# Reordering the hand-over between two stages: gate matrix turned earlier, first gate product ahead of the batch norm, GpSimd's last subtractions held, one pair of norms in another bank

### What is the reference?

```python
xn = layernorm(x)                                  # x: 16 x 256 x 128
out = x + attention(xn) + ffn(xn)
# attention: 16 heads of 8; k and v from a latent of 32
scores = einsum("bihd,bjhd->bhij", q, k) * SCALE
attention = softmax(scores) @ v @ Wo + bo
# ffn: product keys
q = (xn @ Wq + bq).reshape(B, S, 8, 32)
q = (q - q.mean((0, 1, 2))) / sqrt(q.var((0, 1, 2)) + eps) * gamma + beta   # over all tokens and heads
s0, s1 = l2norm(q[..., :16]) @ l2norm(k0).T, l2norm(q[..., 16:]) @ l2norm(k1).T
# the top 4 of each are combined into 16 experts, softmax weights w
out = einsum("bshko,bshk->bso", up[idx], gelu(down[idx] . xn) * w)
```

### Which lines change?

The transposition of the gates' matrix goes from behind the mean's product to ahead of the last chunk's projections, into the other bank, and ScalarE copies it ahead of the last features. The first gate product leaves slot 0 and stands ahead of the mean's product. The last chunk's v rows are copied after the scale, not before it. GpSimd's subtractions for the last chunk wait for the scale, and ScalarE's second parts of that chunk come two slots later. The keys' product goes from slot 3 to slot 0, its use from slot 4 to slot 1. The norms of chunks 2 and 3 are written to the other bank, and wait for the keys' matrix in place of VectorE's clamp of the first pair.

```diff
@@ -155,7 +155,7 @@
         psQ, psK, psV = SJ[:, 0:512], SJ[:, 512:1024], SI[1][:, 0:512]
         psW = psQ
         psF = [SI[0][:, 0:512], SI[0][:, 512:1024], psM]
-        psN = psO
+        psN = [psO[:, 0:P], psM[:, 0:P], psO[:, 2 * P:3 * P], psO[:, 3 * P:4 * P]]
         psG = [SJ[:, 0:512], SJ[:, 512:1024]]
         FILTER = 2
 
@@ -342,12 +342,12 @@
                 if c == 4:
                     act.wait_ge(s["kn2"], 1)
                     A(keys_n[:, :, 1], keys_n[:, :, 0], ACT.Sqrt).then_inc(s["kn3"], 1)
+            act.wait_ge(s["dT"], 1)
+            A(downT[:, :], psX[0][:, 0:E], ACT.Copy).then_inc(s["downT"], 1)
             features(NC - 1, 0)
             features(NC - 1, 1)
             first_part(NC - 1, 0)
             first_part(NC - 1, 1)
-            act.wait_ge(s["dT"], 1)
-            A(downT[:, :], psX[1][:, 0:E], ACT.Copy).then_inc(s["downT"], 1)
             act.wait_ge(s["bc"], 1)
             A(bnv[:, 6:7], bnv[:, 5:6], ACT.Sqrt).then_inc(s["bd"], 1)
 
@@ -362,7 +362,7 @@
                         act.wait_ge(s["n2"], c - 1)
                     A(sq[c % 2], fqT[:, :, c * CH:(c + 1) * CH], ACT.Square,
                       bias=bnv[:, 8:9], scale=bnv[:, 7:8]).then_inc(s["sq"], 1)
-                    if c == 0:
+                    if c == 2:
                         second_part(NC - 1, 0)
                         second_part(NC - 1, 1)
                     act.wait_ge(s["g"], c + 1)
@@ -500,13 +500,16 @@
                 project_f(c)
                 turn_x(c + 1)
                 project_v(c)
+            pe.wait_ge(s["w2"], NW2)
+            mm(psX[0][:, 0:E], down_sb[:, :], ident, start=True, stop=True).then_inc(s["dT"], 1)
             pe.wait_ge(s["xnT"], NC)
             project_f(NC - 1)
             project_qk(NC - 1)
             project_v(NC - 1)
+            pe.wait_ge(s["q_ev"], NC)
+            mm(psG[0], downT[:, :], xnT[:, 0:CH], start=True, stop=True).then_inc(s["g"], 1)
+            pe.wait_ge(s["downT"], 1)
             bn_mean()
-            pe.wait_ge(s["w2"], NW2)
-            mm(psX[1][:, 0:E], down_sb[:, :], ident, start=True, stop=True).then_inc(s["dT"], 1)
 
             def si(n):
 
@@ -517,7 +520,6 @@
                     pe.wait_ge(s["f_ev"], 2 * NC)
                 elif n == 1:
                     pe.wait_ge(s["v_ev"], NC)
-                    pe.wait_ge(s["downT"], 1)
                 else:
                     pe.wait_ge(s["mx"], n - 1)
                 for t in range(BT):
@@ -530,13 +532,15 @@
             def norms(c):
 
                 pe.wait_ge(s["sq"], c + 1)
-                if c >= 2 and c % 2 == 0:
-                    pe.wait_ge(s["n2c"], c // 2)
+                if c == 2:
+                    pe.wait_ge(s["kblk"], 1)
+                elif c >= 4 and c % 2 == 0:
+                    pe.wait_ge(s["n2c"], 1 if c == 4 else c // 2)
 
                 for r in range(2):
                     at = C_GRP + 120 - G * (c % 2) - 8 * r
                     for j in range(TC):
-                        last = mm(psN[32 * j:32 * j + 32, (c // 2) * P:(c // 2 + 1) * P], cst[:, at:at + 32],
+                        last = mm(psN[c // 2][32 * j:32 * j + 32, :], cst[:, at:at + 32],
                                   sq[c % 2][:, r, j * P:(j + 1) * P], start=(c % 2 + r == 0), stop=(c % 2 + r == 2),
                                   tile_position=(0, 32 * j), skip_group_check=True)
                 last.then_inc(s["n2"], 1)
@@ -550,7 +554,7 @@
 
                     pe.wait_ge(s["n2s"], 1)
                     for t in range(NC // 2):
-                        last = turn(psN[:, t * P:(t + 1) * P], rn_t[:, t * P:(t + 1) * P], ident)
+                        last = turn(psO[:, t * P:(t + 1) * P], rn_t[:, t * P:(t + 1) * P], ident)
                     last.then_inc(s["rnT"], 1)
                 n = slot - LAG
                 if 0 <= n < NPAIR * B:
@@ -597,15 +601,13 @@
                 if FILTER <= slot < FILTER + NC:
                     norms(slot - FILTER)
                 c = slot
-                if c < NC:
+                if 1 <= c < NC:
                     if c >= 2:
                         pe.wait_ge(s["g_ev"], c - 1)
                     else:
-                        pe.wait_ge(s["q_ev"], NC)
                         pe.wait_ge(s["k_ev"], NC)
-                        pe.wait_ge(s["downT"], 1)
                     mm(psG[c % 2], downT[:, :], xnT[:, c * CH:(c + 1) * CH], start=True, stop=True).then_inc(s["g"], 1)
-                if slot == 3:
+                if slot == 0:
                     pe.wait_ge(s["krep"], 1)
                     mm(psM[:, 0:NK], keys_rep[:, :, :, :].rearrange("k h a d -> k (h a d)"), cst[0:NK, 0:NK],
                        start=True, stop=True).then_inc(s["kmm"], 1)
@@ -797,13 +799,13 @@
             bn_shift()
             k_ev(NC - 1)
             bn_deviation()
+            bn_scale()
             v_rows(NC - 1)
-            bn_scale()
 
             def inverse_squares(i):
 
                 dve.wait_ge(s["n2"], 2 * i + 2)
-                V.tensor_scalar(rn_t[:, i * P:(i + 1) * P], psN[:, i * P:(i + 1) * P], NORM_EPS ** 2, None, ALU.max)\
+                V.tensor_scalar(rn_t[:, i * P:(i + 1) * P], psN[i], NORM_EPS ** 2, None, ALU.max)\
                     .then_inc(s["n2c"], 1)
                 dve.wait_ge(s["n2c"], i + 1)
                 V.reciprocal(rn_t[:, i * P:(i + 1) * P], rn_t[:, i * P:(i + 1) * P]).then_inc(s["n2r"], 1)
@@ -840,7 +842,7 @@
                                     rden[:, :].rearrange("p (c u) -> p c u", u=2).unsqueeze(3).to_broadcast([P, BT * H // 2, 2, DH]),
                                     ALU.mult).then_inc(s["on"], 1)
                 b = slot // 8 - 1
-                if slot == 4:
+                if slot == 1:
 
                     dve.wait_ge(s["kmm"], 1)
                     V.tensor_tensor(kblk[:, :, :], psM[:, 0:NK].unsqueeze(1).to_broadcast([P, 8, NK]),
@@ -851,7 +853,7 @@
                     dve.wait_ge(s["rnT"], 1)
                     for i in range(NC // 2):
                         last = V.tensor_copy(rn[:, 2 * TC * i:2 * TC * (i + 1), :].rearrange("p (c t) g -> p t c g", t=TC),
-                                             psN[:, i * P:(i + 1) * P].rearrange("p (t c g) -> p t c g", t=TC, g=G))
+                                             psO[:, i * P:(i + 1) * P].rearrange("p (t c g) -> p t c g", t=TC, g=G))
                     last.then_inc(s["rn"], 1)
                 if k in (2, 3) and 0 <= b < B:
 
@@ -916,6 +918,8 @@
             V.memset(top4[:, :, TOP:8], NEG).then_inc(s["pad"], 1)
 
             def residues(c):
+                if c == NC - 1:
+                    pool.wait_ge(s["bn"], 1)
                 for t, nm in enumerate(("q", "k")):
                     pool.wait_ge(s["hi_" + nm], c + 1)
                     if c >= 1:
```

### Where does the old version spend its time?

The page is one execution under the profiler, slowest core; times in us unless marked ns, Lnnn a source line. Parts: engine busy times, 40 slices in busy tenths (PEclk is TensorE's granted clock), DMA queues, the critical chain, the costliest instruction groups (busy, mean ns, idle before and its releaser), DMA issues.

```text
span 375.7 us, 9660 instructions
## 1 busy us (share of the span) xinstructions
PE 327.1 (87%) x3080; PEld 175.1 (47%) x3080; DVE 329.2 (88%) x1407; ACT 254.1 (68%) x388; POOL 255.1 (68%) x544
## 2 busy tenths in 40 slices
PE   3999897976998898989898989898998989898874
PEld 2455553342354454544454545454454544454443
DVE  6599988789779999999999999999999999998561
ACT  3699967867566757667666676766757667667761
POOL 6388876706656777685867767677777675857870
PEclk9999996996599999999999999999999999999999
DMA  4664676029140403242141505050403130000100
GB/s 133 180 182 134 182 177 165 7 58 100 26 77 17 72 26 77 55 49 73 30 87 18 90 12 101 4 100 16 87 25 77 54 50 19 1 17 3 31 16 14
DMA packets 45886, 24.81 MB, mean 66 GB/s; under 512 B 5452, under 2 KB 45708, under 8 KB 45836
## 3 DMA queue, kind: packets, MB, share of 16 engines
q1 hardware_dynamic: 45836, 24.20, 30.3%
HBM read 15.54 MB, written 8.39 MB: 64 GB/s over the span
## 4 chain that ended last, share of the span: by engine, by line
PE 55%; DVE 24%; issue 8%; ACT 8%; POOL 4%; POOLq 0%; ACTq 0%; DVEq 0%
PE bank L590 12%; DVE negm L820 9%; PE bank L650 8%; PE bank L633 8%; PE SI L526 7%; DVE r_sb L885 6%; PE SJ L569 5%; PE SJ L607 2%; ACT s_sb L380 2%; PE bank L675 2%; POOL prod L1038 2%; PE bank L677 2%; PE bank L676 2%; PE bank L539 1%; PE SI L454 1%
## 5 line engine op out<-in xcount | busy, mean ns | idle before, releaser
L820 DVE TENSOR_REDUCE negm<-SI 128x4 f32<-128x1024 f32 x128 | 154.2, 1216 | 5.2 <-PE SI L526 5.0
L413 ACT ACTIVATE Eb<-SJ 128x1024 f32<-128x1024 f32 x128 | 130.6, 1020 | 32.3 <-PE SJ L569 32.2
L1038 POOL TENSOR_TENSOR prod<-r_sb,a 128x1024 f32<-128x1024 f32 x31 | 60.2, 1943 | 26.6 <-issue 25.8
L590 PE MATMUL bank<-Eb,vhat 128*18 128x256 f32 x1024 | 70.3, 394 | 0.0
L526 PE MATMUL SI<-KS,QS 48*128 48x256 bf16 x512 | 51.8, 281 | 15.5 <-DVE negm L820 14.6
L569 PE MATMUL SJ<-QS,KS 50*128 50x256 bf16 x512 | 51.7, 282 | 8.2 <-ACT Eb L413 8.0
L865 DVE MAX8 top<-s_sb 128x8 f32<-128x32 f32 x512 | 50.6, 180 | 4.9 <-ACT s_sb L380 4.9
L526 PEld LDWEIGHTS SI<-KS,QS 48*128 48x128 bf16 x512 | 18.2, 96 | 55.3 <-issue 43.5
L885 DVE MATCH_REPLACE8 r_sb<-top,s_sb 128x36 f32<-128x36 f32 x256 | 43.1, 180 | 0.0
L650 PE MATMUL bank<-cst,prod 128*128 128x128 f32 x256 | 34.5, 278 | 4.2 <-ACT s_sb L380 3.5
L633 PE MATMUL bank<-kblk,fqT 128*128 128x256 f32 x128 | 37.1, 413 | 0.5 <-ACT s_sb L380 0.4
(11 more groups left out here) (144 smaller groups left out, 585.9 us busy)
## 6 DMA issues: line engine op xcount, KB each, us to landing
qk_parts<-parts SPq DMA_DIRECT2D x48, 128.0 KB, 2.4
QS<-qk_parts SPq DMA_DIRECT2D x32, 96.0 KB
KS<-qk_parts SPq DMA_DIRECT2D x32, 96.0 KB
x_sb<-L_attn_x SPq DMA_DIRECT2D x8, 256.0 KB, 3.4
QS<-qk_parts SPq DMA_DIRECT2D x32, 64.0 KB
KS<-qk_parts SPq DMA_DIRECT2D x32, 64.0 KB
out<-ysb SPq DMA_DIRECT2D x16, 128.0 KB, 2.8
QS<-qk_parts SPq DMA_DIRECT2D x32, 32.0 KB
```

The lines of the kernel that those rows point to most:

```text
L413: A(Eb[:, n % 4, :], SJ[:, :], ACT.Exp).then_inc(s["ex"], 1)
L590: last = mm(psO[32 * c:32 * c + 2 * VC, (q % 2) * S:(q % 2 + 1) * S], vhat[:, v0:v0 + 2 * VC], Eb[:, (2 * g + c // 2) % 4, e0:e0 + S], sta ...
L820: V.tensor_reduce(negm[:, bb % 2, :, :, pr].rearrange("p t e -> p e t"), SI[slot % 2][:, :].rearrange("p (e t j) -> p e t j", e=2, j=S), a ...
L1038: TT(prod[:, t, :, :, :], r_sb[:, hs, 0:NK].unsqueeze(2).to_broadcast([P, FH, TOP, NK]), a0[:, hs, :].unsqueeze(3).to_broadcast([P, FH, TO ...
```

### How fast was the old version?

| what | before |
|---|---|
| median of three runs | 374.73 us (374.39 to 374.91) |
| the profiled execution | 377.74 us, span 375.7 us |
| busy share of the span: TensorE, VectorE, ScalarE, GpSimd | 87, 88, 68, 68% |
| granted TensorE clock, 54 to 58, 58 to 62, 62 to 66, 66 to 70 us | 1.00, 0.66, 0.50, 0.99 |
| granted clock, 82 to 86, 86 to 90, 90 to 102, 102 to 106 us | 1.00, 0.57, 0.50, 0.79 |
| TensorE's idle time in 55 to 59 us: ahead of the variance's product, ahead of `si(1)` | 1.25, 0.97 us |
| TensorE's wait ahead of the third norms (69.68 us), ended by VectorE's clamp L806 | 0.48 us |
| products of the split maxima L618, of the keys L610 on TensorE | at 77.96, at 68.47 us |

### What did the forecast say?

Bound by one chain, the batch norm's mean, variance and scale, then the first row maxima, up to TensorE's stream at 60.76 us; gains and losses sum to +0.2 to +0.4 us, so 375.0 us, 372.6 to 376.8.

### Did it help?

Change in run time: +0.95%.

The changed kernel takes 378.81 us (median of four runs, 377.02 to 379.84) where the kernel before takes 374.56 us (374.10 to 374.91): ratio 1.0095, 95% interval 1.0055 to 1.0135. It is slower by about 1%. Ratios are estimated over the executions of both kernels, with a 95% interval, and differ a little from the quotient of two medians.

A forecast was written before the change was run, and what follows sets the result against it.

The forecast's parts named there:

- The solve: Batch norm chain: held subtractions shorten the sum of the squares and the scale, so about 1.0 and 0.55 us go.
- The gate product and the v rows: Before TensorE's stream: gate product puts the mean 1.7 us later, near 56.0 us; last v rows add 0.6 us.
- The wait of 0.48 us ahead of the third norms: On TensorE: the other bank removes it; with the keys' product falling in a wait, -0.8 us.
- the split's price of 0.4 us: GpSimd's additions begin some 4 us later; split at 78.2 us, where TensorE used it at 77.96: +0.4 us.
- The clock, left as a plus or minus: Granted clock, 0.50 in 62 to 66 and 90 to 102 us, may move the time by a microsecond or two.

### Why was the prediction wrong?

It forecast 375.0 us, in 372.6 to 376.8, about no change; the kernel took 378.81 us for 374.56, ratio 1.0095 (1.0055 to 1.0135).

**Main cause.** The change delays the last chunk's subtractions on GpSimd, above all by putting ScalarE's second parts (the second bf16 rounding of that chunk's q and k, which the last two subtractions need) two slots later. GpSimd works in order, so its four additions of the bias to x (9.31 us) start at 69.67 us where they started at 63.66, and the split of the first batch's row maxima, which stands behind them, ends at 79.47 us. TensorE needs it at 77.7 us: it waits 1.85 us, and its clock then falls to half for most of 80 to 86 us. With nothing changed but the additions put behind the split, the kernel took 374.23 us (ratio to the kernel before 0.9963, 0.9931 to 0.9996); with only the second parts put back, 372.73 us (0.9961, 0.9926 to 0.9996). In both the wait is gone and the clock is up there.

**The solve, as forecast.** Holding the subtractions was to free two small operations of the batch norm on VectorE, and did: the sum of the squares fell from 1.15 to 0.16 us and the scale's product from 0.76 to 0.16 us. In the kernel before each of them ended when GpSimd's subtraction did, at 56.68 and 56.67 us and at 59.26 and 59.24 us, while a reciprocal, with one input, took 0.17 us beside the second subtraction and 0.16 us without it:

```profile
58.09 1.15 POOL L924 TENSOR_TENSOR Eb<-Eb,parts 128x512 f32<-128x512 f32 x1 [1.42 <-ACT parts L295]
...
58.30 0.17 DVE L768 RECIPROCAL bnv<-bnv 128x1 f32<-128x1 f32 x1
58.50 0.76 DVE L769 TENSOR_TENSOR bnv<-bnv,vecs 128x1 f32<-128x1 f32 x1
```

The Trainium skill's "GPSIMD Engine Reference", section 1 (Specifications), says that GpSimd shares its SBUF interfaces with VectorE, with contention for VectorE's instructions that have two SBUF inputs. The trace agrees: the two that were stretched have two such inputs.

**The gate product and the v rows, as forecast, up to the stream's start.** With the first gate product ahead of it, the mean's product was forecast near 56.0 us and came at 56.07; the scale was to be ready when it had been, and its last operation starts at 59.30 us in both traces; TensorE's stream was to start 0.6 us later, as the last v rows now stand between the scale and the first maxima, and starts at 61.36 for 60.76 us. Not forecast was that the second scores wait for these v rows too: they come at 60.23 us for 58.32, behind 2.15 us of idle time on TensorE. The wait of 0.48 us ahead of the third norms is gone with the other bank, as forecast: the last norms ahead of the split start 0.48 us sooner than before.

**The step that failed: the split's price of 0.4 us.** The prediction saw that the additions would begin later and that TensorE would wait for the split, but put them at 68 us, 4 us later, and the loss at 0.4 us, where its own times, 78.2 and 77.96 us, give 0.24. They began 6.0 us later: on ScalarE the second parts wait behind the third square, the third square waits for the first norms on TensorE (0.99 us), and these ran at half clock, 64.44 to 65.5 us. The split's product came 1.56 us later, not 0.4. And the wait was priced by its length alone. Behind it the clock fell, the ffn's scores took 2.08 and 1.92 us for 1.13 each, and the first exponentials came at 89.04 for 85.91 us: 3.1 us in all (2.9 counted from the last q row), about eight times the term of the sum. From the split's product to the first exponentials it took 9.5 us for 7.95 before, so about half of the 3.1 us came behind the wait.

**The clock, left as a plus or minus.** The prediction let the clock move the time by a microsecond or two either way. In the traces it follows the waits: in the changed kernel it is 1.00 in 74 to 78 us, then come the wait of 1.85 us and a second one of 1.24 us, and it is 0.50 in 82 to 86 us. Of the eight kernels traced, the five that wait for the split have it at 0.50 to 0.71 in 78 to 82 or 82 to 86 us, and the three that don't have 1.00 in both. The Trainium skill's "TensorE: Matmul & The Clock Gate", Part 1, says that a gate sets the array's clock by how busy TensorE has been recently. The trace agrees. Not all of it hangs on the change: as it stands, the kernel before had a mean clock of 0.982 in 19 of 31 executions and of 0.968 in 12, while the two kernels without the wait had 0.977 to 0.982 in all twenty and the changed kernel 0.959 to 0.973 in its four.

**Why a change that shortens the solve wins nothing from it.** With GpSimd's subtractions held and the second parts two slots later (the hold), and nothing else changed, the kernel before took 374.75 us (0.9998): the first norms came 2.9 us sooner after the last q row (6.8 for 9.7 us), the clock was 1.00 through 58 to 74 us, and TensorE gave that back in a wait of 2.45 us for the split and at the half clock behind it. With the v rows copied behind the scale as well, TensorE idled 2.32 us ahead of the second scores, the clock fell, the first norms came at 10.2 us, and the kernel took 376.45 us (1.0067, 1.0036 to 1.0099). In the whole change the first gate product is also gone from between the second and the third scores: with only the v rows' move undone, TensorE idled 1.11 us there for 0.39 in the kernel with the hold alone, and the time was 377.69 us; with only the gate product's move undone it was 378.39 us. So undoing one of the two shows little. That the gate product's place would be enough by itself wasn't run.

**Theories that fell on the way.** That the gate product's place alone is the cause (378.39 us without its move), that the v rows' place alone is (377.69 us without theirs), and that the clock falls by chance alone (0.977 or above in all twenty executions of the two kernels without the wait).

**What stays open.** From the last q row to the first exponentials the whole change loses 3.3 us against the kernel with the additions behind the split, and the medians differ by 4.6 us. The rest goes with lower mean granted clocks over whole executions, 0.959 to 0.973 in the changed kernel's four and 0.982 in nine of ten of the other; where in those executions the clock was low wasn't seen, but for the one traced. A kernel with the hold and with the additions behind the split, but without the moves of the gate product and the v rows, wasn't run either; the traces suggest it, as the hold alone brought the first norms 2.9 us sooner.

### What carries over to other kernels?

When work is held back on an engine that isn't the bottleneck, follow that engine's queue to the next result that the bottleneck takes from it; the work held pushes everything behind it, however loose that engine looks (GpSimd was 68% busy). Bulky work with a late deadline, like the additions, belongs behind the small result that someone waits for. And price a new wait on TensorE with the clock that may fall behind it: here a wait of 1.85 us put the first exponentials 3.3 us back, against the kernel whose additions stand behind the split.

### What did the runs show of the hardware that was not expected?

Waits of TensorE that differ little went with either level of its clock. The wait of 1.27 us ahead of the last norms is in nearly every kernel, and alone it left the clock at 1.00 in 78 to 86 us; with a wait of 1.31 us for the split ahead of it, the clock was 0.86 and 0.71 in 78 to 82 and 82 to 86 us (the changed kernel with the v rows ahead of the scale), with 1.85 and 1.24 us 0.75 and 0.50 (the changed kernel). Behind the solve, a longest gap of 1.01 us left the clock at 1.00 through 58 to 74 us (the hold alone in the kernel before); gaps of 0.85 and 1.11 us had it at 0.80 and 0.50 in 58 to 62 and 62 to 66 us (the changed kernel with the v rows ahead of the scale), one of 2.32 us at 0.50 in 58 to 62 us (the hold with the v rows behind the scale). At half clock the same four products of the ffn's scores took 2.08 us for 1.13.

A VectorE operation on 128x2 numbers took 1.15 us for 0.16, because of what GpSimd did beside it: it ended within 0.01 us of a subtraction of 128x512. A short chain of such operations can lose more to a neighbour than it costs itself.
